# Second node stage of a graph network: sums in PSUM, a table scaled on ScalarE, two pairs of chunks in turn

### Which function is being tuned?

```python
# end of the second layer (agg and tot are sums over the edges of a node)
agg = agg / jnp.clip(tot, 1e-08, None)[:, None]
x = h + agg                                     # h is x
x = (x - mean(x)) / sqrt(var(x) + 1e-5) * gamma + beta
# around it, in the network
x = _layernorm(x_in + x)                        # second residual and second norm
# start of the third layer
ci = jax.lax.rsqrt(jnp.maximum(out_deg, 1.0))
msg = features[src] * ci[src][:, None]          # the table holds features * ci
```

### Which lines change?

A turn q on VectorE now holds the first half of the work for the chunks 2q and 2q+1 (`a`) and the second half for the two chunks of the turn before (`b`); there are 15 turns. TensorE adds X times the clipped weight to the edge sums, so that the division drops out (the norm's epsilon is scaled with the weight's square instead), and adds beta, X and the normalised rows in PSUM for the second residual. ScalarE writes the table rows with 14 scaled copies per chunk. The loads and stores of SyncE keep their order; only the view of the stored tile is new. Semaphores of other stages are merged, with offsets (`past`), and the others' counts shifted.

```diff
 # SyncE (order of the loop around it unchanged)
             def store_a(c, s):
                 sp.wait_ge(s_n1, c * 1 + 1)
-                sp.dma_start(tab2v[:, bass.ds(c * CH, CH), :], stg[s]).then_inc(s_t2[s], 16)
+                sp.dma_start(tab2v[:, bass.ds(c * CH, CH), :], stg[s].rearrange("p (j c) -> p j c", c=H)).then_inc(s_t2[s], 16)
             load_a(0, 0)
             load_a(1, 1)
             with sp.Fori(0, NC // 2 - 1) as q:
 ...
 # ScalarE
-            def nodes1(q):
-                c = q * 2
-                for s in range(2):
-                    act.wait_ge(s_deg, c + s + 1)
-                    act.activation(sums[s][5], sums[s][4], ACT.Sqrt).then_inc(s_dst, 1)
-                norms2(c * 2 + NC, c * 2 + NC + 1)
-                norms2(c * 2 + NC + 2, c * 2 + NC + 3)
+            def nodes1(q, a=True, b=True):
+                c = q * 2
+                for s in range(2 if b else 0):
+                    act.wait_ge(s_mb, c - 1 + s)
+                    act.activation(sqb[s], stg[s], ACT.Square, scale=H ** -0.5).then_inc(s_qb, 1)
+                for s in range(2 if a else 0):
+                    act.wait_ge(s_ca, c + 1 + s)
+                    act.activation(sma[s][4], sma[s][5], ACT.Sqrt)
+                    act.activation(wsq[s], yrow[s], ACT.Square, scale=H ** -0.5).then_inc(s_qa, 1)
+                def root(sm, n):
+                    act.wait_ge(s_va, n)
+                    act.activation(sm[2], sm[1], ACT.Sqrt, bias=epsc if sm in smb else 0.0).then_inc(s_sd, 1)
+                for s in range(2 if b else 0):
+                    root(smb[s], q * 4 - 1 + s)
+                for s in range(2 if a else 0):
+                    root(sma[s], q * 4 + 1 + s)
+                for s in range(2 if b else 0):
+                    act.wait_ge(s_xo, c - 1 + s)
+                    for j in range(CH):
+                        tick(q)
+                        cast = act.activation(stg[s][:, j * H:(j + 1) * H], X[:, bass.ds((c - 2 + s) * CH + j, 1), :].rearrange("p a c -> p (a c)"),
+                                              ACT.Copy, scale=smb[s][3][:, j:j + 1])
+                    cast.then_inc(s_n1, 1)
 ...
 # TensorE
+            def sum1(c, s):
+                pe.wait_ge(s_ld[s], c * 32 - s * 32 + 64)
+                if is_reg(c) or c > 1:
+                    pe.wait_ge(s_ca, c - 1)
 ...
+            def nodes1(q, a=True, b=True, more=True):
+                c = q * 2
+                for s in range(2 if a else 0):
+                    pe.wait_ge(s_wx, c + 1 + s)
+                    for h in range(2):
+                        mm = pe.matmul(psum[:, 2 * s + h, 0:CH // 2 * H], ident[:, :], halves(wsq[s], h), start=False, stop=True)
+                    mm.then_inc(s_zd, 1)
+                for s in range(2 if more else 0):
+                    sum1(c + 2 + s, s)
+                for s in range(2 if a else 0):
+                    if b:
+                        pe.wait_ge(s_mb, c - 1 + s)
+                    tick(q)
+                    for h in range(2):
+                        to = psum[:, 4 + 2 * s + h, 0:NCOL // 2]
+                        pe.matmul(to, oneP, betas.unsqueeze(1).to_broadcast([P, CH // 2, H]), start=True, stop=False)
+                        pe.matmul(to, ident[:, :], X[:, bass.ds((c + s) * CH + h * (CH // 2), CH // 2), :], start=False, stop=False)
+                for s in range(2 if a else 0):
+                    pe.wait_ge(s_y1, c + 1 + s)
+                    for h in range(2):
+                        mm = pe.matmul(psum[:, 4 + 2 * s + h, 0:NCOL // 2], ident[:, :], halves(yrow[s], h), start=False, stop=True)
+                    mm.then_inc(s_r1, 1)
 ...
 # VectorE; chain1 is dropped
+            def row_mean(c, s):
+                dve.wait_ge(s_r1, c + 1)
+                link(V.tensor_reduce(halved(smb[s][1]), plain(s), AX.X, ALU.add))
+                link(V.tensor_scalar(smb[s][0], smb[s][1], 1.0 / H, None, ALU.mult))
+                wait(dve, s_t2[s], (c - s) * 8)
+                tick(c)
+                V.tensor_tensor(stg[s].rearrange("p (h j c) -> p h j c", h=2, c=H), plain(s),
+                                halved(smb[s][0]).unsqueeze(3).to_broadcast([P, 2, CH // 2, H]), ALU.subtract).then_inc(s_mb, 1)
+                note(V.reciprocal(smb[s][3], sma[s][4]))
+
+            def weighted(c, s):
                 dve.wait_ge(s_agg, c + 1)
 ...
+                V.tensor_tensor(v3(wsq[s]), X[:, bass.ds(c * CH, CH), :], bc(sma[s][0]), ALU.mult).then_inc(s_wx, 1)
+
+            def centred(c, s):
+                t = sums_(s)
+                dve.wait_ge(s_zd, c + 1)
+                link(V.tensor_reduce(halved(sma[s][1]), t, AX.X, ALU.add))
+                link(V.tensor_scalar(sma[s][1], sma[s][1], 1.0 / H, None, ALU.mult))
+                V.tensor_tensor(yrow[s].rearrange("p (h j c) -> p h j c", h=2, c=H), t,
+                                halved(sma[s][1]).unsqueeze(3).to_broadcast([P, 2, CH // 2, H]), ALU.subtract).then_inc(s_ca, 1)
+
+            def second_var(c, s):
+                dve.wait_ge(s_qb, c + 1)
+                V.tensor_reduce(smb[s][1], v3(sqb[s]), AX.X, ALU.add).then_inc(s_va, 1)
+
+            def second_out(c, s):
+                dve.wait_ge(s_sd, c * 2 + 3 - s)
+                link(V.reciprocal(smb[s][0], smb[s][2]))
+                tick(c)
+                V.tensor_tensor(X[:, bass.ds(c * CH, CH), :], v3(stg[s]), bc(smb[s][0]), ALU.mult).then_inc(s_xo, 1)
+
+            def first_var(c, s):
+                note(V.scalar_tensor_tensor(sma[s][2], sma[s][0], EPS, sma[s][0], ALU.mult, ALU.mult))
+                dve.wait_ge(s_qa, c + 1)
+                link(V.tensor_reduce(sma[s][3], v3(wsq[s]), AX.X, ALU.add))
+                V.tensor_tensor(sma[s][1], sma[s][3], sma[s][2], ALU.add).then_inc(s_va, 1)
+
+            def first_out(c, s):
+                dve.wait_ge(s_sd, c * 2 + 1 - s)
+                link(V.reciprocal(sma[s][3], sma[s][2]))
+                link(V.tensor_tensor(v3(yrow[s]), v3(yrow[s]), bc(sma[s][3]), ALU.mult))
+                V.tensor_tensor(v3(yrow[s]), v3(yrow[s]), vec(vecs[0]), ALU.mult).then_inc(s_y1, 1)
 ...
+            def nodes1(q, a=True, b=True):
+                c = q * 2
+                for s in range(2 if b else 0):
+                    row_mean(c - 2 + s, s)
+                for f in (weighted, centred) if a else ():
+                    for s in range(2):
+                        f(c + s, s)
+                for f in (second_var, second_out) if b else ():
+                    for s in range(2):
+                        f(c - 2 + s, s)
+                for f in (first_var, first_out) if a else ():
+                    for s in range(2):
+                        f(c + s, s)
                 own.renew()
```

More of the change, by code:

```diff
@@ L180, in prev, with past @@
         return (it - 1, 1) if g == 0 else (it, 0)
+def past(layer):
+    return 2 * IT * max(layer - 1, 0)
 def inside(it):
@@ L360, in build @@
         ybuf, sbuf_, tbuf, ubuf = (A1[:, NCOL * a:NCOL * (a + 1)] for a in range(4))
-        stg = [A1[:, 2800 + 1008 * s:2800 + 1008 * s + NCOL].rearrange("p (j c) -> p j c", c=H) for s in range(2)]
         small = [A1[:, 4900 + 16 * a:4900 + 16 * a + CH] for a in range(8)]
@@ L366, in build @@
         sums = [small, [A1[:, 5100 + 16 * a:5100 + 16 * a + CH] for a in range(8)]]
+        yrow, wsq, sqb, stg = ([A1[:, NCOL * (2 * a + s):NCOL * (2 * a + s + 1)] for s in range(2)] for a in range(4))
+        sma = [[A1[:, 5376 + 16 * (6 * s + a):5376 + 16 * (6 * s + a) + CH] for a in range(6)] for s in range(2)]
+        smb = [[A1[:, 5568 + 16 * (4 * s + a):5568 + 16 * (4 * s + a) + CH] for a in range(4)] for s in range(2)]
+        betas, oneP = A1[:, 5700:5724].bitcast(BF16), A1[:, 5730:5794].bitcast(BF16)
+        brest, bpart = A1[:, 5800:5848], A1[:, 5850:5898].bitcast(BF16).rearrange("p (a c) -> p a c", a=2)
         stgh = [oneh[:, Q * s:Q * s + Q, :].rearrange("p k c -> p (k c)")[:, 0:CH * RH].rearrange("p (j c) -> p j c", c=RH)
@@ L402, in build @@
         s_rows = sem("s_rows")
-        s_x = [sem(f"s_x{k}") for k in range(T // XC + 1)]
+        s_x = [sem(f"s_x{k}") for k in range(2)]
         s_zr, s_eu, s_zb = sem("s_zr"), sem("s_eu"), sem("s_zb")
@@ L431, in build @@
         s_ld = [sem(f"s_ld{g}") for g in range(2)]
-        s_sum, s_n1 = sem("s_sum"), sem("s_n1")
+        s_n1 = sem("s_n1")
+        s_wx, s_zd, s_ca, s_qa, s_y1, s_r1, s_mb, s_qb, s_xo, s_va, s_sd = (sem(n) for n in (
+            "s_wx", "s_zd", "s_ca", "s_qa", "s_y1", "s_r1", "s_mb", "s_qb", "s_xo", "s_va", "s_sd"))
         s_t2 = [sem(f"s_t2{g}") for g in range(2)]
         s_acz = sem("s_acz")
-        s_oh, s_mm, s_cm = ([sem(f"{n}{a}") for a in (0, 2, 3)] for n in ("s_oh", "s_mm", "s_cm"))
+        s_oh, s_mm, s_cm = ([a, b, b] for a, b in ((sem(n + "0"), sem(n + "2")) for n in ("s_oh", "s_mm", "s_cm")))
         s_na, s_ntp, s_ncp, s_nmm = sem("s_na"), sem("s_ntp"), sem("s_ncp"), sem("s_nmm")
@@ L442, in build @@
```

(113 more changed lines are left out.)

### Where does the old version spend its time?

The page is one execution under the profiler, slowest core; times in us unless marked ns, Lnnn a source line. Parts: engine busy times, 40 slices in busy tenths (PEclk is TensorE's granted clock), DMA queues, the critical chain, the costliest instruction groups (busy, mean ns, idle before and its releaser), DMA issues.

```text
span 3884.7 us, 65424 instructions
## 1 busy us (share of the span) xinstructions
PE 2022.4 (52%) x16733; PEld 1703.4 (44%) x16734; DVE 2548.3 (66%) x6874; ACT 585.6 (15%) x1260; POOL 1857.6 (48%) x1973
## 2 busy tenths in 40 slices
PE   3657999920077777773444222344688622333610
PEld 2446899920055555563322122334577522233300
DVE  6454555578867667773899855555777555556788
ACT  1300000035522212111111100000233200000121
POOL 0257776610068888887000177777100177777000
PEclk9755555555555666776777655555555555555855
DMA  3734444311177788995444111111011111111023
GB/s 106 250 111 119 119 119 104 93 56 53 64 145 129 142 154 150 172 167 78 153 146 146 55 19 19 18 19 18 18 30 28 31 19 19 19 19 18 2 43 56
DMA packets 593860, 313.53 MB, mean 81 GB/s; under 512 B 481512, under 2 KB 547095, under 8 KB 593784
## 3 DMA queue, kind: packets, MB, share of 16 engines
q1 hardware_dynamic: 499144, 266.59, 25.2%
q0 software_dynamic: 94080, 45.66, 10.5%
q10 hardware_dynamic: 560, 0.40, 0.0%
HBM read 185.76 MB, written 126.71 MB: 80 GB/s over the span
## 4 chain that ended last, share of the span: by engine, by line
DVE 17%; DMA 12%; issue 11%; POOL 5%; PE 4%; ACT 2%; DVEq 1%; POOLq 1%; ACTq 0%; SPq 0%
DMA A<-tab,idx 11%; POOL A L716 4%; PE psum L1304 2%; DVE A L1794 2%; DVE A L1791 2%; DVE A L1785 1%; DVE A L1802 1%; DVE X L1802 1%; PE psum L1352 1%; ACT A L951 1%; POOL idx L706 1%; ACT X L1058 1%; DVE ACC L2101 1%; DVE A L2047 1%; DVE A L2050 1%
## 5 line engine op out<-in xcount | busy, mean ns | idle before, releaser
L716 POOL DMA_INDIRECT A<-tab,idx x1176 | 1140.0, 969 | 424.6 <-issue 285.8
L807 POOL DMA_INDIRECT agg<-ACC x392 | 614.2, 1567 | 152.6 <-issue 133.2
L1742 DVE TENSOR_TENSOR ACC<-ACC,psum 128x98 f32 (+5 forms) x1176 | 357.5, 304 | 373.0 <-PE psum L1187 189.5
L1187 PE MATMUL psum<-A 128*128 128x49 f32 x2320 | 522.2, 414 | 70.3 <-DVE A L1715 44.3
L1187 PEld LDWEIGHTS psum<-A 128*128 128x128 f32 x2320 | 505.2, 330 | 87.2 <-DVE A L1715 57.1
L1304 PE MATMUL psum<-A,oneh 128*128 128x48 bf16 x6960 | 346.6, 214 | 363.0 <-DVE A L1732 363.0
L1304 PEld LDWEIGHTS psum<-A,oneh 128*128 128x128 bf16 x6960 | 323.6, 116 | 376.5 <-issue 360.4
L706 POOL COPY idx<-gsrc 128x4 int32 (+1 forms) x294 | 60.1, 204 | 723.2 <-DMA tab<-A 365.6
L1301 PE MATMUL psum<-oneb,oneh 128*128 128x1 bf16 x1160 | 176.5, 179 | 379.7 <-DVE A L1732 379.6
L1301 PEld LDWEIGHTS psum<-oneb,oneh 128*128 128x128 bf16 x1160 | 137.9, 119 | 391.5 <-issue 340.5
L1285 PE MATMUL psum<-ACC,ident 128*128 128x350 f32 x448 | 162.8, 530 | 208.1 <-DMA ACC<-agg 206.5
(11 more groups left out here) (281 smaller groups left out, 3618.1 us busy)
## 6 DMA issues: line engine op xcount, KB each, us to landing
agg<-A SPq DMA_DIRECT2D x196, 200.0 KB, 2.6
ACC<-agg SPq DMA_DIRECT2D x112, 350.0 KB, 5.2
A<-srcrow SPq DMA_DIRECT2D x49, 512.0 KB
A<-tab,idx POOLq DMA_INDIRECT x1176, 2.5
tab<-ACC SPq DMA_DIRECT2D x49, 324.0 KB, 2.2
tabh<-oneh SPq DMA_DIRECT2D x28, 504.0 KB, 2.9
A<-relrow SPq DMA_DIRECT2D x49, 256.0 KB
ACC<-tabh SPq DMA_DIRECT2D x15, 720.0 KB
```

The costliest lines, as they stand in the source:

```text
L716: pool.indirect_dma_start(to(g * Q + k), None, table[:, :], bass.IndirectOffsetOnAxis(ap=idx[:, g, k:k + 1], axis=0)).then_inc(s_ga[g * Q ...
L807: pool.indirect_dma_start(aggs[k][:, :], bass.IndirectOffsetOnAxis(ap=tgt[o][:, k:k + 1], axis=0), osum[o][:, k, 0:C1], None, compute_op=A ...
L1187: mm = pe.matmul(psum[:, 2 * g + k // 2, at:at + C0], oneh0[:, g * Q + k, tile[w]], gat[:, g * Q + k, 0:C0], start=True, stop=True)
L1742: link(V.tensor_tensor(a, a, ps, ALU.add))
```

### How long did it take before?

| what | us |
|---|---|
| median of three runs | 3886.15 |
| the profiled execution, its own time | 3886.88 |
| its span | 3884.7 |
| VectorE busy in the span | 2548.3 (66%) |
| TensorE busy in the span | 2022.4 (52%) |
| ScalarE busy in the span | 585.6 (15%) |
| second node stage, first edge sum to end of the stage | 1846 to 2200 |
| VectorE busy in the stage | 333.02 |
| TensorE busy in the stage | 162.79 |
| ScalarE busy in the stage | 65.17 |

### Faster or slower?

The edit cost 8.2% of the run time.

The kernel takes 4206.63 us (median of four runs, 4204.88 to 4208.38), against 3886.82 us before (four runs, 3884.63 to 3889.3): a ratio of 1.0823, 95% interval 1.0804 to 1.0841. That is 319.8 us slower; the prediction said 285.

A forecast was written before the change was run, and what follows sets the result against it. The prediction took each turn as one chain through all engines, 48.5 us; twelve turns 582 us, opening about 23, last two turns 29, so the stage ends about 285 us later: 4171 us, range 4105 to 4235.

The forecast's parts named there:

- the order of SyncE's program: SyncE: a pair's stores precede the loads of the pair after next, with table rows one turn later; stage about 285 us later.
- VectorE from the first row mean to the start of the copies: VectorE up to the first variance: 14 operations at 0.8 us, plus linked small ones and TensorE's additions; 18 us a turn.
- 28 scaled copies on ScalarE: ScalarE: 28 copies a turn, each somewhat shorter in issue than a 0.215 us small activation; 5 us, each perhaps 0.1 to 0.35.
- stores, loads, up to the first sum: SyncE: from the last scaled row, over stores and loads, to TensorE's first sum; 7.5 us a turn.
- TensorE's edge sums of the next pair, with the weight columns: TensorE: sums started after idling, 12.5 us, and 1.3 us for the separate weight columns, each turn.
- additions of beta and X on TensorE: TensorE: beta and X, at eight f32 passes in 2.00 us or a little faster; 2.9 us a turn.
- just in time: Kernel before: TensorE's sums of the next pair end at 2024.47, just in time for VectorE, which bounds the stage.
- The opening: Start of the stage, before the twelve full turns: about 23 us from 1853.
- the last two turns: End of the stage, after the twelve full turns: 29 us.
- TensorE's order, sums ahead of beta and X: TensorE rival, named in the experiments: its order makes the turn long; sums last would give 23 to 26 us, below 3900.
- the 28 copies: ScalarE rival, named in the experiments: scaled copies bound the turn; one copy would give about 25 us, below 3900.
- The strongest way to the other side: SyncE: loads do not wait behind stores; a turn is 23 us, the time 3866 us; given little, faster 0.04.

### Why the prediction held, and where its sum was short

**The main cause is the order of SyncE's program.** In the changed kernel the stores of a pair wait for scaled rows that are made one turn later than before, and the loads for the next turn stand behind them in SyncE's program. With only the loads moved ahead of those stores, the change took 3912.8 us against 3897.55 us for the kernel before on the same chip: 15 us over it, where the change as made is 320 us over it (4206.63 against 3886.82). Each difference is taken within one set of runs, so some 305 us of the 320 are that order: a turn of the stage fell from 50.9 to 25.7 us. The same fault put into the kernel before, stores ahead of loads, cost 254 us with nothing else changed.

**The prediction's chain, step by step.** It took one turn as one chain through all engines, in six parts, and forecast 48.5 us; the turns measured 50.9. The parts in one turn of the changed kernel (times in brackets are us from the start of the span):

| part | forecast | measured |
|---|---|---|
| VectorE from the first row mean to the start of the copies | 18 | 18.9 (2029.64 to 2048.55) |
| 28 scaled copies on ScalarE | 5 | 6.4 |
| stores, loads, up to the first sum | 7.5 | 7.4 (2004.19 to 2011.63) |
| TensorE's edge sums of the next pair, with the weight columns | 13.8 | 13.85 (to 2025.48) |
| additions of beta and X on TensorE | 2.9 | 2.8 (to 2028.31) |
| additions of the normalised rows of the first chunk, and a signal | 1.3 | 1.3 (to 2029.64) |

One reading ahead of the sum was off: in the kernel before, TensorE's sums are not just in time. They end at 2024.47 and VectorE reads them from 2028.75, 4.3 us later. No term of the sum uses it.

**Where it was short.** The term that was mis-sized most is the copies. The forecast took each as somewhat shorter in issue than a small activation of 0.215 us; they issue every 0.229 us (6.42 us for 28), 1.4 us a turn and 17 us in twelve. A copy of 48 columns lasts 0.319 us in the trace. The Trainium skill, in "ScalarE: Activation LUTs", under "What ACT_TABLE_LOAD costs", puts an activation with constant scale and bias at 186 ns and 0.833 ns per element, adds about 93 ns for each operand read from a column, and lets neighbours overlap by about 93 ns; for 48 elements that is an estimate of 319 ns each and 226 ns apart. The trace agrees, with 319 and 229 ns.

VectorE's part was 0.9 us short, 11 us in twelve turns. The forecast counted 14 wide operations there at 0.8 us; 16 stand before the copies, as the reductions for the first variance of both chunks come ahead of them. That is 1.6 us more. What it left for small operations and TensorE's additions together, 6.8 us, measured 6.1 (18.9 less 16 times 0.8). These 6.1 us hold a wait of 1.43 us for the additions of X times weight, which ran at the low clock (4.85 us for eight passes, where eight passes of the same width take 2.42 at the high one). So the count of the wide operations is what fell short there, and the low clock stayed inside what was allowed.

The opening came 4 us later than forecast (1879.6 against 1876) and the last two turns took 32 us in place of 29. Together 17, 11, 4 and 3 are 35 us, and the stage ended 36 us later than forecast (2522.4 against 2486). The kernel's time was 36 us above the forecast as well (4206.63 against 4171).

**The rivals.** That TensorE's order, sums ahead of beta and X, was the cause: with the sums put last the kernel still took 4088.03 us, 190 us over the kernel before, as it left the stores, loads and sums in the chain from one turn to the next. That the 28 copies were: with one plain copy per chunk in place of 14 scaled ones it took 4153.04 us, 255 us over. Each is a part of that chain and worth its own length; neither breaks it.

**The strongest way to the other side** had the loads free of the stores, 23 us a turn and 3866 us. With them free the turn was 25.69 us and the kernel was no faster than before (ratio 1.0043). The condition was right and the turn too short. The forecast gave no sum for its 23 us. Measured, the turn was 5.7 us from the first row mean to the additions of X times weight, 4.85 for these, 11.15 for the sums, 2.8 for beta and X, and 1.2 to the next row mean. TensorE had idled 4.6 us ahead of the 4.85, and its granted clock had fallen from 1.00 to 0.50; with the 2.42 us that these passes take at the high clock the turn would be 23.3 us, an estimate. So the low clock accounts for 2.4 of the 2.7 us by which the turn exceeds the forecast. With beta and X moved into that gap as well, the clock stayed at 1.00, the turn was 22.99 us, and the kernel took 3879.89 us against 3895.72, a ratio of 0.9955. The move also took 2.8 us out of the chain behind the sums; no run separates the two. So the work taken from VectorE (68 us in the stage) is worth 16 us once both orders are right; ScalarE's copies and the landing of their stores take a part of the rest, as VectorE waited 24.8 us for stores there. How much would be left with cheaper copies was not tried.

### What carries over to other kernels?

When a stage is split over two turns, look at the queue that issues its DMAs before anything else: a store that now belongs to an older chunk still holds back every load behind it in the program, and the loads must be issued as many turns ahead as the stores have moved back. Draw the turn as a ring through all engines and add up its longest loop; shares of busy time (VectorE fell by 68 us) say nothing of it. An engine that got more work in bursts also needs its own order looked at: work that is ready early belongs into its idle gap.

### What did the runs show of the hardware?

- An activation of 48 columns with its scale in a column lasts 0.319 us and issues every 0.229 us, so 14 copies of 48 columns take 3.2 us where one unscaled copy of 672 columns lasts 0.75 us (1.42 us for two that overlap).
- In a gap of 4.6 us on TensorE the granted clock fell from 1.00 to 0.50, and the eight f32 passes of 336 columns behind it took 4.85 us instead of 2.42. The Trainium skill, in "TensorE: Matmul & The Clock Gate", under "Wait — 56ns, not 53.3ns?", has matmuls of N columns start N / 1.2 GHz apart while cold, and N / 2.4 GHz and some 2.5 ns apart once warm. Loads of weights in the sums stood 0.56 us apart at the low clock and about 0.29 us at the high one, which agrees if each recorded f32 pass is two of 336 columns (an estimate of 0.560 and 0.285 us). Among the additions of beta and X, a bf16 pass of 336 columns held up the next by 0.14 us and two f32 passes by 0.57, twice as long for each f32 one.
- The same kernel took 3886.82, 3897.55 and 3895.72 us in three sets of runs, so only times of one set compare. Between the first two the difference lies ahead of this stage: its first edge sum started at 1846.1 us, and at 1857.1 in the run of the kernel before with its stores first.
